# Operands of the attention scores copied through DRAM, and experts' rows addressed by packed registers

## The chip, the cores and the metric

The kernel runs on one core of a Trainium2 chip. The metric is the device time of one execution in microseconds (us). TensorE (PE, with its weight loads as PEld), VectorE (DVE), ScalarE (ACT), GpSimd (POOL) and SyncE (SP) each run a stream of instructions of their own and meet at semaphores; here SP issues nearly all DMA transfers, and POOL the indirect ones.

## What is computed

Four transformer layers on x of 16 sequences x 256 tokens x 128 features (4096 tokens), each with a residual:

```python
    x = x + _L0_attn_ref(_layernorm(x, axis=-1), ...
    x = x + _L0_ffn_ref(_layernorm(x, axis=-1), ...
```

Layers 0, 2 and 3 have an attention of 16 heads with 8 dimensions each (with a decay, a Gaussian bias, and relative positions); layer 1 has a state-space stage and a dense MLP. The second halves of layers 1, 2 and 3 are mixtures of experts: 8 experts of which a token takes 2, then 12 of which it takes 3, then 8 of which it takes 2. For layer 3:

```python
        top2_w, top2_idx = jax.lax.top_k(g, 2)
        hid = jax.nn.relu(jnp.einsum('bsh,ehf->bsef', h, W1))
        expert_out = jnp.einsum('bsef,efh->bseh', hid, W2)
        top2_out = jnp.take_along_axis(expert_out, top2_idx[..., None], axis=2)
        return jnp.sum(top2_out * top2_w[..., None], axis=2)
```

## The kernel before

The program runs its stages one after the other: a norm n0, attention a0, norm and MLP f0 of layer 0; state space and dense MLP; sparse experts m1; attention a2; experts m2; preparation of relative positions, attention a3, its tail; experts m3.

**Attention** (class `Attention`, used by a0, a2 and a3). The 16 sequences go one by one; inside, the loop is software-pipelined over 16 steps, one for each unit, a unit being two heads' scores of 128 queries against 256 keys. A step has a score product (L406, bf16, 48 rows deep, the operand `qk` in `keep`), a pass of DVE over the scores (L757 in a0, L575 and L880 in a2, L1175 in a3), an exponential on ACT (L509), transposes (L417), numerators split into two fp16 parts (L517 on ACT, L582 on DVE), and products with the values (L436). While sequence b is at its steps, PE, ACT and POOL prepare sequence b+1 in the gaps: projections from step 1 on (lines differ by stage), a split into three bf16 parts on POOL (L334, L348, L349) from step 3, and at steps 7 to 14 eight *selections*: six products each (L464) of a 0/1 matrix `select` with the parts, which bring each head's 8 dimensions and six part pairs to 48 rows, and one eviction on ACT (L526) into the operand buffer of the other parity. Before the loop, the first sequence's eight selections stand in the open. In a3, SP stores each unit's numerators to DRAM (L1088) and fetches a band of relative scores (L1080, four DMAs) for half of a sequence at units 5 and 13.

**Sparse experts** (`sparse_experts`, m1, m2 and m3). The 32 tiles of 128 tokens are routed in three spans of 8, 16 and 8 tiles. For a span, DVE finds each token's experts, ranks it among the tokens of its expert, pads each expert's count to whole blocks of 128 rows, and gives out slots. POOL scatters the tokens' rows into the DRAM buffer `dispatched` (L2002). Then blocks run one after the other: SP loads the block's expert's weights (L2025; the expert is read into a register, L2024), the rows (L2030) and stores the answers of an earlier block (L2034); PE turns the rows (L1797), multiplies up (L1806) and down (L1815); ACT or DVE apply the nonlinearity; DVE takes the result (L1965). When a span's blocks are stored, POOL gathers each tile's answers (L2011) and DVE adds them to x by weight (L1973). A span with K choices and E experts counts tiles x K + E blocks, so that the three stages have 88, 132 and 88. Rings hold 8 blocks of weights and rows and 4 of answers; SP runs the rows 3 blocks behind the weights, and a store 5 blocks behind the rows.

Both DRAM buffers are cleared once, by four DMAs that SP issues behind the loads of the weights at the program's start (16.9 MB).

## Time and profile before

| | us |
|---|---|
| median of 3 runs | 3771.53 (3767.41 to 3785.15) |
| the profiled execution | 3765.45 |
| its span in the profile | 3763.7 |
| attention a0, 35 to 715 | 680 |
| f0 with its norm, 715 to 851 | 136 |
| m1 (8 experts, 2 chosen), 1065 to 1343 | 278 |
| attention a2, 1366 to 2057 | 691 |
| m2 (12 experts, 3 chosen), 2083 to 2509 | 426 |
| attention a3, 2639 to 3357 | 718 |
| m3 (8 experts, 2 chosen), 3474 to 3764 | 290 |

The three attention stages are 2089 us of the span and the three sparse ones 994. The profile is one execution, taken by the hardware profiler. Start times are counted from the span's start. PEclk is the granted TensorE clock as a share of full speed: each moment has one of two levels, 0.5 and 1 (1.2 and 2.4 GHz), so a value between them is a mixture. A matmul's duration is modelled, so a busy PE need not be a PE at its peak. A row of a stretch lists its length and then the busy time of PE, PEld, DVE, ACT and POOL in this order, with the count of instructions. In the first group of rows below, the stretches from 464.06 and 481.72 are steps 0 to 6 and 7 to 14 of a0's eleventh sequence, and 683.02 begins step 7 of its last one; 1795.62 and 1812.55 are the same of a2's eleventh, 2025.00 step 7 of its last; 3111.27 and 3325.62 are step 7 of a3's eleventh and last. "A <- B" in the waits means that A sat idle until B's semaphore came.

### The profile page before, as it was taken

How to read it: one execution, taken by the hardware profiler on the slowest of the kernel's cores; microseconds unless marked ns; L12 is line 12 of the kernel's file. 1: busy time of each engine (PE TensorE's matmuls, PEld its weight loads, DVE VectorE, ACT ScalarE, POOL GpSimd, SP SyncE). 2: the span in 40 equal slices, each digit the busy share in tenths (PEclk: the TensorE clock that was granted, in tenths of full speed). 3: DMA queues.
4: the chain of work that ended last, by engine and by line, in shares of the span. 5: the costliest groups of instructions: out<-in, count | busy, mean ns of one | idle time of the engine just before them, and what ended most of it. 6: DMA issues, size and time to landing. Idle time of an engine off the chain costs nothing. (4 is left out here: it accounts for less than half of the span.)

```text
span 3763.7 us, 77407 instructions
## 1 busy us (share of the span) xinstructions
PE 2870.1 (76%) x20969; PEld 2101.9 (56%) x20969; DVE 2418.0 (64%) x8183; ACT 2045.7 (54%) x4794; POOL 1098.7 (29%) x1397
## 2 busy tenths in 40 slices
PE   5888888554757658888897588829788888887784
PEld 3555555332446536666665478725555555566684
DVE  5888888846364448888878522243588788788422
ACT  4666666402411148888886244413688787753121
POOL 2222222002044321111110550341544454510614
PEclk8667767555869958778775699969687777768897
DMA  6000000000037500000000487716333333354564
GB/s 247 1 0 0 0 0 0 1 0 1 0 98 201 163 27 2 1 1 0 0 1 1 147 227 200 212 35 281 94 88 89 95 89 90 94 102 87 172 181 130
DMA packets 368862, 297.01 MB, mean 79 GB/s; under 512 B 163046, under 2 KB 314956, under 8 KB 367588
## 3 DMA queue, kind: packets, MB, share of 16 engines
q1 hardware_dynamic: 354276, 264.85, 24.6%
q0 software_dynamic: 14336, 29.39, 2.6%
q8 instruction: 89, 1.46, 0.2%
q14 instruction: 161, 1.32, 0.1%
HBM read 168.55 MB, written 125.57 MB: 78 GB/s over the span
## 5 line engine op out<-in xcount | busy, mean ns | idle before, releaser
L509 ACT ACTIVATE scratch<-scratch 128x256 f32<-128x256 f32 x1536 | 696.0, 502 | 346.3 <-POOL scratch L698 165.0
L417 PE MATMUL bank<-ident,scratch 128*128 128x128 f32 x3072 | 668.5, 356 | 99.1 <-DVE scratch L582 78.8
L417 PEld LDWEIGHTS bank<-ident,scratch 128*128 128x128 f32 x3072 | 431.9, 177 | 336.3 <-issue 195.4
L582 DVE SCALAR_TENSOR_TENSOR scratch<-bank,scratch 128x512 f16<-128x512 f32 x768 | 524.4, 683 | 58.2 <-ACT scratch L517 36.1
L406 PE MATMUL bank<-keep 48*128 48x256 bf16 x1536 | 370.7, 332 | 24.0 <-DVE scratch L1175 10.7
L464 PE MATMUL bank<-scratch,select 128*128 128x256 bf16 x2304 | 378.5, 311 | 7.1 <-POOL scratch L349 7.1
L436 PEld LDWEIGHTS bank<-scratch 128*128 128x128 f16 x6144 | 297.7, 105 | 116.7 <-DVE scratch L588 77.7
L436 PE MATMUL bank<-scratch 128*128 128x27 bf16 (+1 forms) x6144 | 290.8, 180 | 67.3 <-DVE scratch L588 64.1
L2011 POOL DMA_INDIRECT scratch<-answers,scratch x224 | 212.1, 947 | 419.1 <-DMA answers<-scratch 257.0
L1806 PE MATMUL bank<-scratch,arena 128*128 128x128 f32 x2464 | 333.6, 279 | 0.0
L517 ACT ACTIVATE scratch<-bank 128x512 f16<-128x512 f32 x512 | 300.7, 587 | 58.5 <-PE bank L417 57.2
L1806 PEld LDWEIGHTS bank<-scratch,arena 128*128 128x128 f32 x2464 | 304.3, 194 | 0.1
L1815 PE MATMUL bank<-arena,scratch 128*128 x2112 | 287.2, 276 | 1.0 <-DVE scratch L1952 0.6
L863 ACT ACTIVATE scratch<-w_iota,scratch 128x256 f32<-128x256 f32 x512 | 275.9, 592 | 0.0
L334 POOL CAST scratch<-scratch 128x512 bf16<-128x512 f32 x192 | 102.7, 535 | 559.4 <-ACT scratch L839 498.2
L464 PEld LDWEIGHTS bank<-scratch,select 128*128 128x128 bf16 x2304 | 233.1, 110 | 55.5 <-issue 7.7
L1815 PEld LDWEIGHTS bank<-arena,scratch 128*128 128x128 f32 x2112 | 261.5, 193 | 1.5 <-issue 1.4
L757 DVE TENSOR_SCALAR scratch<-bank 128x512 f32<-128x512 f32 x256 | 176.1, 688 | 122.1 <-PE bank L406 107.7
L1853 ACT ACTIVATE scratch<-bank,arena 128x128 f32<-128x128 f32 x528 | 151.0, 368 | 186.2 <-PE bank L1806 185.1
L526 ACT ACTIVATE keep<-bank 128x512 bf16<-128x512 f32 x384 | 224.6, 585 | 50.6 <-PE bank L464 49.7
L2002 POOL DMA_INDIRECT dispatched<-keep,scratch x224 | 216.2, 965 | 114.6 <-issue 67.4
L575 DVE TENSOR_SCALAR scratch<-bank 128x512 f16<-128x512 f32 x256 | 175.5, 686 | 106.9 <-PE bank L417 90.2
(249 smaller groups left out, 4714.3 us busy)
## 6 DMA issues: line engine op xcount, KB each, us to landing
arena<-in_experts SPq DMA_DIRECT2D x176, 256.0 KB
numerators<-scratch SPq DMA_DIRECT2D x256, 168.0 KB
arena<-in_experts SPq DMA_DIRECT2D x132, 322.0 KB
relative_keys<-scratch SPq DMA_DIRECT2D x32, 832.0 KB, 3.5
scratch<-dispatched SPq DMA_DIRECT2D x308, 64.0 KB
answers<-scratch SPq DMA_DIRECT2D x308, 64.0 KB
arena<-relative_keys SPq DMA_DIRECT2D x128, 144.0 KB
scratch<-numerators SPq DMA_DIRECT2D x32, 312.0 KB, 3.6
```

The source lines that it names most:

```text
L406: ins = pe.matmul(self.b_score[u % 2][:, e * SEQ:(e + 1) * SEQ], self.qk[rows, 0, j, g, qt * P:(qt + 1) * P], self.qk[rows, 1, j, g, :], s ...
L417: ins = pe.transpose(self.b_tr[u % 2][:, (e * QT + kt) * P:(e * QT + kt + 1) * P], self.p[:, u % P_RING, e, self.pad + kt * P:self.pad + ( ...
L436: ins = pe.matmul(self.b_o[:, h * PARTS * VCOLS:h * PARTS * VCOLS + wide], self.pT[:, u % T_RING, n, (e * QT + kt) * P:(e * QT + kt + 1) * P],
L464: ins = pe.matmul(to[:, g * SEQ:(g + 1) * SEQ], m.select[:, which, part, first + g, :], self.parts[part][:, which * SEQ:(which + 1) * SEQ] ...
L509: ins = act.activation(self.p[:, u % P_RING, e, self.numbers], self.s[:, u % S_RING, e, :], ACT.Exp, bias=self.ext[:, u % S_RING, e:e + 1] ...
L517: act.activation(self.pT[:, u % T_RING, 0, :], self.b_tr[u % 2][:, :], ACT.Copy, scale=NUMERATOR_SCALE).then_inc(self.hi_ready, 1)
L526: act.activation(self.qk[:, which, j, first:first + 2, :].rearrange("p g n -> p (g n)"), bank()[:, :], ACT.Copy).then_inc(self.proj_free, 1)
L582: dve.scalar_tensor_tensor(self.pT[:, slot, 1, :], self.b_tr[u % 2][:, :], NUMERATOR_SCALE, self.pT[:, slot, 0, :], ALU.mult, ALU.subtract ...
L863: ins = act.activation(square[:, u % S_RING, e, :], w["iota"][:, :], ACT.Square, scale=width[:, j, qt, h:h + 1], bias=offset[:, j, qt, h:h ...
L1806: ins = pe.matmul(b_up[n % 2][:, c * P:(c + 1) * P], wring[:, slot, c * P:(c + 1) * P], xT[:, n % 2, :], start=True, stop=True)
L1815: ins = pe.matmul(b_out[n % 2][:, 0:D], hT[:, n % 2, c, :], wdown[:, ds(ex, 1), c * D:(c + 1) * D].rearrange("p e d -> p (e d)"), start=(c ...
L2002: pool.indirect_dma_start(xd, bass.IndirectOffsetOnAxis(ap=place_u[:, T, k:k + 1], axis=0), keep[:, T, :], None).then_inc(scattered[h], 16)
```

## The change

It has two parts.

**Attention.** The matrix `select`, its products and evictions are gone. Instead, once POOL has split q and k of sequence b+1, SP stores the parts at step 7 (q) and 8 (k) to a DRAM buffer `operand_rows` in three DMAs each, a part that is used several times being stored several times, and at steps 9 and 10 loads the 48 rows of every head group back by two DMAs each, with the layout of `qk`. PE waits for these loads ahead of a sequence's first score, POOL for the stores ahead of the next split. For the first sequence they stand ahead of the loop. In a3 all this goes through the same SP queue as the numerators and the bands, in the order unit's numerators, band, rows.

**Sparse experts.** The spans are 8, 8 and 16 tiles. Each expert has one region of 32 blocks in DRAM, so a partly filled block of one span is continued by the next, and the three stages have 71, 107 and 71 blocks. The DRAM slot and the expert of a block are packed into one word, expert x used + slot, which DVE computes and SP reads once; the expert comes by a division, the slot by the remainder, and the row loads and stores are addressed by register. Answers are gathered in four lists (16, 8, 4 and 4 tiles) and combined at up to one per 0.6 block. The routing is written with a scan instead of shifted sums. The buffers have 454 blocks each, and their clearing (12 DMAs, 59.5 MB) is issued by SP in f0.

```diff
-        self.select = self.sb("select", [P, 2, PARTS, GROUPS, P], BF16)
+        self.operand_rows = nc.dram_tensor("operand_rows", [2, D, len(Q_PARTS), SEQ], BF16).ap()
...
-Q_PARTS, K_PARTS = (0, 0, 1, 1, 0, 2), (0, 1, 0, 1, 2, 0)
+Q_PARTS, K_PARTS = (0, 0, 0, 1, 1, 2), (0, 1, 2, 0, 1, 0)
+RUNS = (((0, 3, 0, True), (3, 2, 1, True), (5, 1, 2, True)), ((0, 3, 0, False), (3, 2, 0, False), (5, 1, 0, False)))
...
-    RAW_AT, SPLIT_AT, SELECT_AT, PREPARE_AT = 1, 3, 7, 9
-    SELECTS = 2 * GROUPS // 2
+    RAW_AT, SPLIT_AT, ROWS_AT, LOAD_AT, PREPARE_AT = 1, 3, 7, 9, 9
...
-        def select(b, bank, n):
-
-            which, first = divmod(2 * n, GROUPS)
-            to = bank()
-            if n == 0:
-                pe.wait_ge(self.qk_split, b + 1)
-            for g in range(2):
-                for part in range(PARTS):
-                    ins = pe.matmul(to[:, g * SEQ:(g + 1) * SEQ], m.select[:, which, part, first + g, :],
-                                    self.parts[part][:, which * SEQ:(which + 1) * SEQ],
-                                    start=(part == 0), stop=(part == PARTS - 1))
-            ins.then_inc(self.proj_full, 1)
-
         def banks(b, j):
             bank = ProjectionBanks(self, pe, b, j, True)
-            return project(b, j, bank) + [lambda n=n: select(b, bank, n) for n in range(self.SELECTS)]
+            return project(b, j, bank)
...
-            pe.wait_ge(self.proj_free, self.taken(b, self.proj_steps))
+            for loaded in self.rows_loaded:
+                pe.wait_ge(loaded, 2 * 16 * (b + 1))
...
+    def store_rows(self, sp, b, which, first):
+
+        sp.wait_ge(self.qk_split, b + 1)
+        sp.sem_inc(self.sync_fence, 1)
+        if not first:
+
+            for loaded in self.rows_loaded:
+                sp.wait_ge(loaded, 2 * 16 * b)
+                sp.sem_inc(self.sync_fence, 1)
+        for row, count, part, same in RUNS[which]:
+            frm = self.parts[:, part:part + (1 if same else count), which, :]
+            sp.dma_start(self.m.operand_rows[which, :, row:row + count, :],
+                         frm.broadcast_to([P, count, SEQ]) if same else frm).then_inc(self.rows_stored[which], 16)
+
+    def load_rows(self, sp, b, j, half, scored):
+
+        for which in range(2):
+            sp.wait_ge(self.rows_stored[which], 16 * len(RUNS[which]) * (b + 1))
+            sp.sem_inc(self.sync_fence, 1)
+        if scored is not None:
+            sp.wait_ge(self.sc_full, scored)
+            sp.sem_inc(self.sync_fence, 1)
+        for which in range(2):
+            frm = self.m.operand_rows[which, :, :, :].rearrange("(g s d) n k -> s (d n) g k", s=2, d=HD)[half]
+            sp.dma_start(self.qk[HALF * half:HALF * half + DEPTH, which, j, :, :], frm).then_inc(self.rows_loaded[half], 16)
+
+    def sync(self, sp, each_unit=None):
+
+
+        def one(b, j, first, last):
+            for step in range(UNITS):
+                if each_unit is not None:
+                    each_unit(b, step, last)
+                if last:
+                    continue
+                for n in range(2):
+                    if step == self.ROWS_AT + n:
+                        self.store_rows(sp, b + 1, n, False)
+                    if step == self.LOAD_AT + n:
+                        self.load_rows(sp, b + 1, 1 - j, n, None if first else UNITS * b)
+
+        for n in range(2):
+            self.store_rows(sp, 0, n, True)
+        for n in range(2):
+            self.load_rows(sp, 0, 0, n, None)
+        self.sequences(sp, one)
...
-        def take_selected(b, j, bank, n):
-            which, first = divmod(2 * n, GROUPS)
-            act.activation(self.qk[:, which, j, first:first + 2, :].rearrange("p g n -> p (g n)"), bank()[:, :],
-                           ACT.Copy).then_inc(self.proj_free, 1)
...
+            def each_unit(b, u, last):
+                store(b, u)
+                if u == 5:
+                    band(b, 1)
+                if u == PAIRS + 5 and not last:
+                    band(b + 1, 0)
 
             band(0, 0)
-            A.sequences(sp, one)
+            A.sync(sp, each_unit)
...
-SPANS = (8, 16, 8)
+SPANS = (8, 8, 16)
...
+REGION = TOKENS // P
+REGION_LOG2 = 5
+GATHERED = (16, 24, 28, 32)
 W_RING, XB_RING, Y_RING, G_RING = 8, 8, 4, 8
 AHEAD = 3
-
-
-def blocks_of(experts, top):
-
-    return [tiles * top + experts for tiles in SPANS]
+GATHER_LAG, GATHER_PACE = 4, 0.6
...
+def full_blocks(tiles, experts, top):
+
+    return tiles * top - (experts - 1)
+
+
+def begun_blocks(tiles, experts, top):
+
+    return tiles * top + experts - 1
+
+
+def parts_of(experts, top):
+
+    ends = [full_blocks(FIRST_TILE[h] + SPANS[h], experts, top) for h in range(len(SPANS) - 1)]
+    ends.append(begun_blocks(TILES, experts, top))
+    return [end - start for start, end in zip([0] + ends, ends)]
+
+
+def used_blocks(experts, top):
+
+    return REGION * experts + parts_of(experts, top)[-1]
...
+            combined_at, at = [], 0.0
+            for _, _, end_, _ in answers:
+                at = max(at + GATHER_PACE, end_ + GATHER_LAG)
+                combined_at.append(at)
...
-                ex = sp.value_load(owner_i[0:1, h, b:b + 1], min_val=0, max_val=E - 1)
+                both[n] = sp.value_load(both_i[b:b + 1, h:h + 1], min_val=0, max_val=E * used - 1)
+                ex = both[n] // used
...
+            both = {}
+
+            def rows_at(buffer, n):
+                at = both[n] % used
+                return by_block(buffer)[ds(at, 1)].rearrange("n p d -> (n p) d")
...
-                sp.dma_start(xb[:, n % XB_RING, :], xd[n * P:(n + 1) * P, :]).then_inc(xb_full[n % XB_RING], 16)
+                sp.dma_start(xb[:, n % XB_RING, :], rows_at(xd, n)).then_inc(xb_full[n % XB_RING], 16)
...
-                sp.dma_start(yd[n * P:(n + 1) * P, :], y[:, n % Y_RING, :]).then_inc(y_stored[n % Y_RING], 16)
+                sp.dma_start(rows_at(yd, n), y[:, n % Y_RING, :]).then_inc(y_stored[n % Y_RING], 16)
...
-        dispatch_parts = [part.rearrange("(p r) d -> p (r d)", p=P) for buffer in (xd, yd)
-                          for part in (buffer[0:P * CLEARED], buffer[P * CLEARED:])]
+        rows_, at_once = P * used_blocks(L2_EXPERTS, 3), P * CLEARED
+        dispatch_parts = [buffer[a:min(a + at_once, rows_)].rearrange("(p r) d -> p (r d)", p=P) for buffer in (xd, yd)
+                          for a in range(0, rows_, at_once)]
...
+        def clear_dispatch(sp):
             sp.wait_ge(zeros_set, 1)
             for part in dispatch_parts:
                 sp.dma_start(part, areas["arena2"][:, 0:part.shape[1]]).then_inc(zeros_stored, 16)
```

On PE, in a0's steps in the first sequence, a selection of six products stood behind a step's eight value products:

```order
L436 MATMUL bank<-scratch 128x27
L436 MATMUL bank<-scratch 128x18
L464 MATMUL bank<-scratch,select 128x256 x6
L406 MATMUL bank<-keep 128x256 x2
L417 MATMUL bank<-ident,scratch 128x128 x4
L436 MATMUL bank<-scratch 128x27
```

The same place now, with L413, L424 and L443 for L406, L417 and L436:

```order
L443 MATMUL bank<-scratch 128x27
L443 MATMUL bank<-scratch 128x18
L413 MATMUL bank<-keep 128x256 x2
L424 MATMUL bank<-ident,scratch 128x128 x4
L443 MATMUL bank<-scratch 128x27
```

The six products of `select` are gone, and nothing stands in their place. On SP, which was empty in a0 and a2, the loop's body now holds for each sequence:

```order
L503 DMA operand_rows<-scratch 128x3x256
L503 DMA operand_rows<-scratch 128x2x256
L503 DMA operand_rows<-scratch 128x256
L503 DMA operand_rows<-scratch 128x3x256
L503 DMA operand_rows<-scratch 128x2x256
L503 DMA operand_rows<-scratch 128x256
L509 REGISTER_ALU
L512 ISA
L516 DMA keep<-operand_rows 48x8x256 x4
```

Three stores each of q and k and the four loads are the copies; each load is preceded by waits for the stores. In the sparse stages, one block on SP before:

```order
L2024 TENSOR_LOAD scratch
L2024 ISA x2
L2025 ISA
L2025 DMA arena<-in_experts 128x512
L2030 DMA scratch<-dispatched 128x128
L2034 DMA answers<-scratch 128x128
```

And now, with L2144, L2146, L2157 and L2161 for L2024, L2025, L2030 and L2034:

```order
L2144 TENSOR_LOAD scratch
L2144 ISA x2
L2146 ISA
L2146 DMA arena<-in_experts 128x512
L2157 ISA
L2157 DMA scratch<-dispatched 128x128
L2161 DMA answers<-scratch 128x128
```

One register instruction (the remainder) came ahead of the rows' load, and the one ahead of the weights' load now divides; the count of DMAs is the same.

## Rows read from the trace of the kernel before

**Rows 1.** Busy time by stretch: A:B length, engines' busy us (xcount), PEclk, DMA share, GB/s.
```profile
464.06:481.72 17.66, 17.00 (x109) 10.78 (x109) 13.51 (x42) 10.68 (x25) 4.08 (x11) 0.52 0.00 0
481.72:501.97 20.25, 17.62 (x164) 12.18 (x164) 17.44 (x54) 14.95 (x33) 4.82 (x14) 0.83 0.00 0
683.02:701.28 18.26, 15.78 (x116) 10.74 (x115) 16.90 (x53) 11.39 (x26) 1.54 (x8) 0.50 0.00 1
1795.62:1812.55 16.93, 16.33 (x120) 11.36 (x119) 13.44 (x42) 15.14 (x37) 6.16 (x9) 0.70 0.00 0
1812.55:1835.30 22.75, 20.27 (x167) 13.75 (x166) 18.73 (x62) 19.13 (x43) 0.00 (x0) 0.73 0.00 0
2025.00:2042.97 17.97, 16.42 (x118) 11.29 (x118) 16.42 (x53) 15.26 (x34) 0.00 (x0) 0.50 0.00 1
3111.27:3134.19 22.92, 20.64 (x167) 13.85 (x166) 19.73 (x67) 18.78 (x41) 9.39 (x7) 0.73 0.34 93
3325.62:3343.31 17.69, 16.60 (x118) 11.31 (x118) 16.27 (x61) 11.41 (x25) 0.00 (x0) 0.50 0.43 112
```

**Rows 2.** The page's costliest groups: line, names, count, busy us, mean ns, idle before.
```profile
L464 PE MATMUL bank<-scratch,select 128*128 128x256 bf16 x2304 | 378.5, 311 | 7.1 <-POOL scratch L349 7.1
```

**Rows 3.** Who waited for whom (us, times, longest), long stretches of a0, a2, a3.
```profile
DVE scratch L757 <- PE bank L406: 107.3, 87, 19.0
DVE scratch L575 <- PE bank L417: 87.8, 79, 2.7
DVE scratch L1175 <- DMA arena<-relative_keys: 61.3, 23, 23.5
```

**Rows 4.** Busy time by stretch: the block loops of m1, m2 and m3.
```profile
1104.20:1302.50 198.30, 149.20 (x1137) 133.98 (x1137) 85.94 (x293) 33.42 (x87) 79.80 (x84) 0.98 0.69 195
2134.30:2454.60 320.30, 276.66 (x2229) 254.24 (x2229) 88.02 (x314) 149.84 (x524) 121.57 (x129) 1.00 0.77 212
3513.10:3714.90 201.80, 180.31 (x1481) 168.76 (x1481) 55.85 (x206) 51.95 (x87) 79.74 (x84) 0.99 0.67 193
```

**Rows 5.** Timeline of SP's queue in m3: start, us, line, operation.
```profile
3600.54 0.35 SPq L2025 DMA_DIRECT2D arena<-in_experts  x1
3600.93 0.43 SPq L2030 DMA_DIRECT2D scratch<-dispatched  x1
3601.40 0.43 SPq L2034 DMA_DIRECT2D answers<-scratch  x1
3602.70 0.35 SPq L2025 DMA_DIRECT2D arena<-in_experts  x1
```

**Rows 6.** Who waited for whom, in m3's block loop.
```profile
PEld bank L1797 <- DMA scratch<-dispatched: 32.1, 56, 2.1
```

**Rows 7.** Busy time by stretch: from a0's last sequence into layer 1.
```profile
668.66:918.60 249.94, 121.87 (x546) 81.31 (x546) 155.18 (x486) 69.28 (x189) 33.88 (x49) 0.50 0.00 1
```

**Rows 8.** Timeline at the openings of a0 (PE) and a3 (SP, DVE).
```profile
46.03 8.34 PE L464 MATMUL bank<-scratch,select 128*128 128x256 bf16 x48 [4.01 <-POOL scratch L349]
55.06 0.40 PE L406 MATMUL bank<-keep 48*128 48x256 bf16 x4 [0.69 <-ACT keep L526]
...
2658.52 2.71 SPq L1080 DMA_DIRECT2D arena<-relative_keys  x4
...
2664.29 0.42 DVE L1175 CUSTOM_DVE_ANT_0 scratch<-bank,arena 128x256 f32<-128x256 f32 x1 [23.53 <-DMA arena<-relative_keys]
```

**Rows 9.** The page's DMA issues: names, queue, count, KB each, us to landing.
```profile
relative_keys<-scratch SPq DMA_DIRECT2D x32, 832.0 KB, 3.5
scratch<-numerators SPq DMA_DIRECT2D x32, 312.0 KB, 3.6
```

**Rows 10.** One line's instructions, 3716 to 3764 us: count, ns min/median/max, first and last start.
```profile
L2011 POOL DMA_INDIRECT scratch<-answers,scratch x23: 940/945/947, 3716.7 to 3744.2; - x23
```

**Rows 11.** Timeline of DVE at m3's routing.
```profile
3479.73 0.15 DVE L1893 TENSOR_TENSOR scratch<-scratch 128x16 f32<-128x16 f32 x1
```

**Rows 12.** DMA issues of the first 100 us, the last clear.
```profile
answers<-arena SPq DMA_DIRECT2D x1, 3328.0 KB, 40.5
```

More of the change, by code:

```diff
@@ L257, in __init__ @@
         self.fv = m.carve(QT * D)
-        self.parts = [half(2 * SEQ) for _ in range(PARTS)]
+        self.parts = half(PARTS * 2 * SEQ).rearrange("p (n w k) -> p n w k", n=PARTS, w=2)
         self.left_over = m.carve(2 * SEQ)
@@ L794, in _ @@
             A.gpsimd(pool)
+        @block.sync
+        def _(sp):
+            A.sync(sp)
         @block.tensor
@@ L1089, in store @@
                     .then_inc(p_stored[u % P_RING], 16)
-            def one(b, j, first, last):
-                for u in range(UNITS):
-                    store(b, u)
-                    if u == 5:
-                        band(b, 1)
-                    if u == PAIRS + 5 and not last:
-                        band(b + 1, 0)
+            def each_unit(b, u, last):
[4 more added lines that the diff above has]
+                    band(b + 1, 0)
             band(0, 0)
-            A.sequences(sp, one)
+            A.sync(sp, each_unit)
             for s in range(P_RING):
@@ L1343, with layer0_mlp @@
 QUANTIZE_LINKS = 11
-def layer0_mlp(nc, m, w, weights_ready, keep):
+def layer0_mlp(nc, m, w, weights_ready, keep, beside):
     name = "f0"
@@ L1365, in layer0_mlp, with _ @@
     with nc.Block() as block:
+        @block.sync
+        def _(sp):
+            beside(sp)
         @block.scalar
@@ L1706, in sparse_experts @@
     E, K, HT = experts, top, WIDEST
-    NBs = blocks_of(experts, top)
-    NB, blocks = max(NBs), sum(NBs)
+    NBs = parts_of(experts, top)
+    blocks = sum(NBs)
+    used = used_blocks(E, K)
+    assert max(NBs) <= P and REGION == 1 << REGION_LOG2
+    LISTS = len(GATHERED)
     first_block = [sum(NBs[:h]) for h in range(len(SPANS))]
@@ new lines, in route @@
+                link(ins)
+                dve.tensor_copy(place_u[:, tiles, :], place_).then_inc(place_ready, 1)
+                here = by_expert(cum)
+                last_part = h + 1 == len(SPANS)
+                if last_part:
+                    lists = LISTS
+                    dve.tensor_copy(counts[:, 0, :], carry)
+                    for n, tile in enumerate(GATHERED[1:]):
+                        ins = dve.tensor_tensor(counts[:, n + 1, :], carry, here[:, :, tile - 1 - FIRST_TILE[h]], ALU.add)
+                    link(ins)
+                else:
+                    lists = 1
+                    dve.tensor_tensor(base, base, here[:, :, HT - 1], ALU.add)
+                    link(dve.tensor_tensor(carry, carry, here[:, :, HT - 1], ALU.add))
+                    link(dve.tensor_copy(counts[:, 0, :], carry))
@@ new lines, in route @@
+                n_ = lists * E
+                by_list = lambda a: a[:, 0:n_].rearrange("p (s e) -> p s e", e=E)
+                link(dve.tensor_scalar(counts_i[:, 0:n_], flat(counts[:, 0:lists, :]), float(P - 1) if last_part else 0.0, None, ALU.add))
+                link(dve.tensor_scalar(counts_i[:, 0:n_], counts_i[:, 0:n_], -P, None, ALU.bitwise_and))
+                dve.tensor_copy(bound[:, 0, :], done_blocks)
+                link(dve.tensor_scalar(flat(bound[:, 1:1 + lists, :]), counts_i[:, 0:n_], 1.0 / P, None, ALU.mult))
```

194 lines of the change are left out of this document (106 added, 88 removed).

## The prediction

> **What bounds the kernel now.** I read the page's costliest groups first, then the busy time of each engine in short stretches, then the waits, and last the timeline of SP's queue where the experts run. The change touches two kinds of stage, each with its own limit, so each is read by itself.
>
> In the three attention stages (a0, a2, a3) a unit of one sequence is one step, sixteen to a sequence. Two engines are nearly full. In a0 the first seven steps of a mid sequence take 17.66 us, of which PE is busy 17.00 and DVE 13.51; the next eight take 20.25, PE 17.62, DVE 17.44 [rows 1]. In those eight the selection products of the next sequence stand: L464 holds PE for 378.5 us over the kernel [rows 2]. DVE's waits for PE in the long stretches are 107.3 us in a0 and 87.8 in a2 [rows 3]; a3 waits 61.3 us for its band from DRAM instead.
>
> In the sparse stages (m1, m2, m3) the block is the unit, and the loop's blocks follow each other at 198.30/87 = 2.28 us, 320.30/131 = 2.45 and 201.80/87 = 2.32 [rows 4] (88, 132 and 88 blocks, so one interval less each). PE is busy for 0.75, 0.86 and 0.89 of it. SP issues three DMAs a block, and from one weight load to the next its queue takes 3602.70 - 3600.54 = 2.16 us with no wait shown [rows 5]. PE waits for the rows that SP fetches: its weight loads 32.1 us in m3, 56 times [rows 6]. So SP's queue and PE lie within some 10% of each other, and SP is the one that runs late.
>
> **Attention: what the copies take away.** The trace holds the experiment already: the last sequence of each stage prepares no next one, so it has no selections and no projections. Its steps 7 to 14 take 18.26, 17.97 and 17.69 us where a mid sequence takes 20.25, 22.75 and 22.92 [rows 1]. In these steps the projections are over, so the difference is that of the selections with their eight evictions: 1.99, 4.78 and 5.23 us. Fifteen sequences of each stage have it: 30 + 72 + 78 = **180 us** off. The floor on the way down is DVE, which I assume stays as in the last sequence.
>
> **Attention: what is given back.** First the clock. In a0 the granted clock is 0.52 in steps 0 to 6 and 0.83 in steps 7 to 14, which hold the selections; in the last sequence, without them, it is 0.50 [rows 1], and from 668.66 on it stays at 0.50 for 250 us [rows 7]. So the dense selections are what brings PE to the upper of its two levels (2.4 GHz), and without them I expect the lower one (1.2 GHz) for most of these stages. The 18.26 us of the last sequence were reached at that lower level, so its half is paid for. Steps 0 to 6 of a2 are not: 16.93 us at 0.70, PE 16.33 busy with 120 products. At a0's level, 17.66 us with 109 products [rows 1], 120 would take 19.4 us, 2.5 more, times 15 = +38. The ends are 0 (the clock stays) and 16.33 x 0.70/0.52 = 22.0, i.e. 5.1 more, +76; I take 38 because a0's is the row of the same work at that clock.
>
> The Trainium skill says the same in one sentence that speaks against this change: in TensorE: Matmul & The Clock Gate, "Part 1: The HAM clock gate", the default state is throttled and activity releases the throttle. The trace agrees, with 0.83 beside selections and 0.50 without. By that rule alone the freed PE time would buy nothing where PE is the bound; that is the first rival below.
>
> Second the copies. A sequence now takes six stores and four loads on SP at steps 7 to 10. In a0 and a2 SP was idle. The nearest rows are the stores and loads of a3: issue 0.43 us for a simple row DMA [rows 5], 2.71/4 = 0.68 for a band load [rows 8], landing 3.5 us for a store to DRAM and 3.6 for a load from it [rows 9]. One trip is 6 x 0.43 + 3.5 + 4 x 0.68 + 3.6 = 12.4 us, from step 7 to the next sequence's first product at step 16, about 20 us. It is hidden in the loop by some 8 us; if the cover went, PE would wait at the first product of every sequence. In the three stage openings it is in the open, where 48 selections took from 46.03 to 55.06, 9.0 us [rows 8]: +3.4 each in a0 and a2, so +7. In a3 the stores stand on SP behind the first four band loads, which end at 2658.52 + 2.71 = 2661.23; the copies land 12.4 us later, at 2673.6, where DVE now begins at 2664.29 [rows 8]: +9. In the loop of a3, SP holds the numerators' stores and the band loads too; the next band is fetched at step 13, and steps that are shorter give it less lead. Besides the opening's 23.53 the wait for it is 61.3 - 23.5 = 38 us [rows 3, 8]. I add 1 us a sequence, +15; the ends are 0 and 78, all that a3 gains.
>
> Attention: -180 + 38 + 7 + 9 + 15 = **-111 us**.
>
> The Trainium skill prices a DMA's fixed part at about 2.0 us, most of it the receipt from the target memory (DMA: Bandwidth & Descriptors, "Anatomy of one DMA"). By it the trip would be 9.3 us instead of 12.4, and the landings of 3.5 and 3.6 us here are above it; the sum goes by the landings.
>
> **Sparse stages: what goes.** Padding by span is replaced by one region of 32 blocks for each expert, so the three stages walk 71, 107 and 71 blocks instead of 88, 132 and 88. At today's pace 17 x 2.28 + 25 x 2.45 + 17 x 2.32 = **139 us** off. The tails shrink too. In m3, 23 gathers follow from 3716.7 to 3744.2, at 1.25 us each [rows 10], after the last block. Now the tiles are answered in four lists, with the last list four tiles: by the pace in the code about 11 gathers of m1 and m3 are left at the last block instead of 24, and 15 of m2 instead of 36. That is 13 x 1.25 = 16 and 21 x 1.25 = 26, less some 3 us in each for the last store, which older gathers hid: 13 + 23 + 13 = **49 us** off.
>
> **Sparse stages: what is added.** A block's slot and expert now come in one word, and SP divides for the expert and takes the remainder for the rows. Beside the divide, which stands where a product stood, the order shows one more register instruction a block, and the row load and store get their address from a register. No division is in the trace. The gap from the end of the answers' store to the next weight load, 3601.83 to 3602.70, is 0.87 us [rows 5]; it holds the read of the word and three register instructions, some 0.2 each. A register-addressed weight load takes 0.35, the two row DMAs 0.43 [rows 5]. The ends: 0.08 us less a block (the row load gets as cheap and the new instruction is hidden), 249 x -0.08 = -20; and 0.87 more, +217. I take +0.15, one such instruction less a part of the cheaper DMAs: **+37**. The routing's first part gets some ten more small DVE operations ahead of the first scatter, of 0.15 us as the one at 3479.73 [rows 11], with their links 2 us a stage: +6. The later parts are routed under running blocks.
>
> Sparse: -139 - 49 + 37 + 6 = **-145 us**.
>
> **At no cost.** The clearing of the two dispatch buffers moves from n0 to f0 and grows from 16.9 to 59.5 MB, since 32 blocks for each of 12 experts are kept. The last of the four clears of now landed 40.5 us after its issue [rows 12], so 3.5 times as much takes some 143 us. f0 and the stage behind it show a DMA share of 0.00 [rows 7], f0 alone lasts from 715 to 851 us, 136 us, and m1, the first to need it, starts 215 us after f0 ends. Without that cover it would cost 143 us. Nothing else is on SP there. The load of the selection matrices (1.5 MB) goes, hidden behind the first stage.
>
> **Sum.** 3765.45 (the profiled execution, span 3763.7 and 1.75 around it) - 111 - 145 = 3509. The median of the runs shown lies 6 us above that execution, so I predict 3515.
>
> **Rivals.**
> *The clock takes the gain.* PE stays at the lower level and becomes the bound of each attention stage: a0 gains nothing, a2's 72 meet the 76, a3, which waits for its band in the first steps anyway, keeps 78 less the band's 15, and the openings' 16 are paid: attention 0 + 4 - 63 + 16 = -43. For it: PE at 17.00 of 17.66. Against: steps 7 to 14 of the last sequences were shorter at 0.50 [rows 1]. It gives 3765 - 43 - 145 + 6 = 3583.
> *DVE alone sets the pace.* The clock and the band keep up, so 38 and 15 are not given back, and SP's register work hides behind PE: 3515 - 53 - 37 = 3425. For it: DVE's waits for PE, 107.3 and 87.8 us [rows 3], would go whole. Against: the granted clock of 0.50.
> *SP becomes the bound of the blocks.* A division as long as the whole gap of 0.87 us puts the pace at about 3.1 us: +217 instead of +37, 3695; at half of that 3605. For it: SP has 2.16 of 2.28 to 2.45 us filled already. Against: register instructions that are there cost a fraction of the gap.
> *Slower than before: the copies come late.* If stores to DRAM and loads back queue up (the loads wait on SP for the landing of all six stores, and in a3 the band loads and numerators stand behind them), PE waits at the first product of all 45 following sequences. The 256 us gained are lost at 256/45 = 5.7 us of wait each, so from a trip of 12.4 + 8 + 5.7 = 26 us on, twice what the rows make it; at 30 us it gives 3515 + 45 x 9.6 = 3947. Against: landings of 3.5 us, and a DMA share of 0.00 in a0 and a2.
> *It doesn't do what it says:* clears that reach past 1065 us would delay m1, for which they would have to run at under half the rate shown.
>
> **Chances.** Forecast 0.60 (3440 to 3570); clock 0.13; DVE alone 0.12; SP bound 0.11; late copies 0.03; clears 0.01. The range 3400 to 3630 reaches to the second and the first rival and takes in SP's cost up to half the gap above the forecast. A measurement here can tell about 0.5%, 19 us, from no change: faster 0.95, same 0.02, slower 0.03.
>
> **What would show it.** In the profile after: L464 and L526 gone, steps 7 to 14 of mid sequences near 18 us, and a granted clock near 0.5 over a0; steps 0 to 6 of a2 at 19; no wait of PE for the operands' loads except in the openings; DVE of a3 starting 9 us later against its stage; 249 blocks; SP's distance between weight loads 2.2 to 2.4 us; about 11 gathers behind the last block of m1 and m3; clears landed before 900 us. It is wrong if PE's clock in the attention stages stays above 0.7, if the blocks' pace goes past 2.7 us, or if PE waits for the loads in the loop.

## The result and the profile after

The changed kernel takes 3561.11 us (median of 4 runs, 3556.67 to 3567.13) where the kernel before takes 3770.36: a ratio of 0.9439, with a 95% interval of 0.941 to 0.9467. By the medians that is 209 us less, by the ratio 211. Every later run also has its ratio to the kernel before, measured beside it; what two kernels differ by in us is taken from these ratios. The profiled execution, the slowest of the four, has a span of 3565.3 us, 198.4 less than before. The prediction was 3515 us in a range of 3400 to 3630: the sign and the range held, but the gain was 46 us smaller than forecast.

Where it came from is seen in the busy time by stage, here of the changed kernel (a0; norm and f0; m1; a2; m2; a3; m3; the columns are those of [rows 1]):

```profile
35.00:690.00 655.00, 555.69 (x3844) 367.69 (x3844) 543.40 (x1669) 387.38 (x867) 145.31 (x400) 0.64 0.19 39
690.00:826.00 136.00, 64.89 (x193) 43.55 (x193) 73.02 (x221) 16.31 (x32) 4.91 (x8) 0.50 0.82 351
1044.00:1279.00 235.00, 139.31 (x999) 126.38 (x999) 111.23 (x505) 31.16 (x79) 121.96 (x128) 0.84 0.57 160
1302.00:1987.00 685.00, 616.50 (x4064) 424.24 (x4064) 549.65 (x1730) 522.00 (x1187) 98.10 (x144) 0.53 0.18 37
2013.00:2364.00 351.00, 242.33 (x1895) 224.99 (x1895) 122.08 (x550) 126.23 (x437) 183.42 (x192) 0.88 0.67 187
2493.00:3200.00 707.00, 593.04 (x3937) 403.30 (x3938) 569.87 (x1922) 497.64 (x1106) 348.67 (x272) 0.52 0.51 127
3319.00:3565.00 246.00, 169.05 (x1283) 157.45 (x1283) 86.65 (x434) 45.07 (x78) 122.15 (x128) 0.84 0.58 166
```

Against the table of before, a0 goes from 680 to 655, a2 from 691 to 685, a3 from 718 to 707: 42 us from the attention half. m1 goes from 278 to 235, m2 from 426 to 351, m3 from 290 to 246, with the unrounded starts 163 us. State space and dense MLP (826 to 1044, before 851 to 1065) take some 4 us more: PE is busy 126.65 us there instead of 121.76, at a mean clock of 0.66 instead of 0.68. So the sparse half gave more than the 145 us of the prediction, and the attention half 42 instead of 111. The mean granted clock of the three attention stages is given as 0.64, 0.53 and 0.52. The 0.64 of a0 is too high. The first entry of the clock in this profile stands at 179.1 us, and ahead of it the column reads 1.00, though the transposes take as long there as at the lower level. Their lines in three stretches, from 95 to 135, from 453 to 462 (clock 1.00) and from 490 to 570 us (clock 0.50), with the time of one in ns (min/median/max):

```profile
L424 PE MATMUL bank<-ident,scratch x64: 417/421/473, 95.7 to 132.8; 128*128 128x128 f32 x64
L424 PE MATMUL bank<-ident,scratch x16: 272/273/329, 452.7 to 460.3; 128*128 128x128 f32 x16
L424 PE MATMUL bank<-ident,scratch x128: 417/421/473, 490.9 to 568.6; 128*128 128x128 f32 x128
```

From 179.1 us on, a0's mean is 0.54.

The steps of single sequences in the changed kernel: a0, steps 7 to 14 and 15 to 0; a2, steps 0 to 6 and 7 to 14, and 7 to 14 of its last sequence; a3, steps 7 to 14 of a mid and of the last one:

```profile
463.85:482.12 18.27, 15.81 (x117) 10.74 (x116) 16.94 (x53) 11.40 (x26) 4.79 (x14) 0.50 0.43 86
482.12:487.58 5.46, 4.40 (x31) 3.06 (x31) 4.55 (x15) 3.37 (x9) 0.78 (x3) 0.50 0.00 0
1731.42:1751.37 19.95, 19.95 (x121) 13.80 (x120) 13.66 (x42) 15.72 (x38) 6.15 (x9) 0.50 0.28 66
1751.37:1770.43 19.06, 16.59 (x119) 11.30 (x118) 17.60 (x57) 15.22 (x34) 0.00 (x0) 0.50 0.11 14
1955.46:1973.43 17.97, 16.43 (x118) 11.30 (x118) 16.43 (x53) 15.26 (x34) 0.00 (x0) 0.50 0.00 1
2961.18:2980.54 19.36, 16.62 (x119) 11.31 (x118) 16.94 (x61) 14.88 (x33) 9.40 (x7) 0.50 0.78 184
3168.14:3186.25 18.11, 16.59 (x118) 11.31 (x118) 16.27 (x61) 11.40 (x25) 0.00 (x0) 0.50 0.42 109
```

In a0 the eight steps that held the selections take 18.27 us at a clock of 0.50, as the last sequence of before did (18.26, [rows 1]). In this sequence of a2, PE is busy in all of steps 0 to 6: 19.95 of 19.95 us, where before 16.33 of 16.93 were busy at 0.70. Steps 7 to 14 of a2 and a3 are 1.1 and 1.3 us longer than in the last sequences, though neither has a selection any more.

Over the fourteen middle sequences (2 to 15) of each profiled execution the starts of the score products give these means, in us; the two kernels with idle products are explained below:

| stage, kernel | step 0 | 1 to 6 | 7 to 14 | 15 | sequence |
|---|---|---|---|---|---|
| a0 before | 1.22 | 16.39 | 20.36 | 3.02 | 40.99 |
| a0 changed | 1.79 | 15.42 | 18.26 | 3.69 | 39.15 |
| a0 idle products in 7 to 14 | 1.21 | 16.34 | 20.39 | 3.00 | 40.94 |
| a0 idle products in 9 to 12, 14 | 1.26 | 16.08 | 19.73 | 2.75 | 39.81 |
| a2 before | 1.23 | 16.26 | 22.04 | 2.59 | 42.12 |
| a2 changed | 1.78 | 17.25 | 19.06 | 3.42 | 41.53 |
| a2 idle products in 7 to 14 | 1.10 | 16.77 | 22.45 | 2.15 | 42.47 |
| a3 before | 1.10 | 17.71 | 22.35 | 2.21 | 43.37 |
| a3 changed | 1.79 | 17.32 | 19.37 | 3.50 | 41.98 |
| a3 idle products in 7 to 14 | 1.10 | 18.03 | 20.70 | 2.30 | 42.12 |

The copies land as the DMA issues on the profile's page show (count, KB each, us to landing), the clears beside f0:

```profile
keep<-operand_rows SPq DMA_DIRECT2D x192, 192.0 KB, 4.3
answers<-arena SPq DMA_DIRECT2D x5, 5120.0 KB, 100.1
operand_rows<-scratch SPq DMA_DIRECT2D x96, 192.0 KB, 2.1
```

The block loops of the sparse stages, to be held against [rows 4], and SP's queue in m3, against [rows 5]:

```profile
1084.80:1250.30 165.50, 120.36 (x916) 108.64 (x916) 73.98 (x253) 26.83 (x70) 85.49 (x90) 0.97 0.68 192
2062.20:2330.10 267.90, 222.07 (x1804) 206.15 (x1804) 76.90 (x282) 120.86 (x424) 136.63 (x145) 0.99 0.78 213
3359.10:3528.50 169.40, 149.28 (x1192) 138.82 (x1192) 49.60 (x183) 41.80 (x70) 85.74 (x91) 0.98 0.66 188
```

```profile
3502.45 0.34 SPq L2146 DMA_DIRECT2D arena<-in_experts  x1
3503.01 0.33 SPq L2157 DMA_DIRECT2D scratch<-dispatched  x1
3503.44 0.37 SPq L2161 DMA_DIRECT2D answers<-scratch  x1
3504.62 0.33 SPq L2146 DMA_DIRECT2D arena<-in_experts  x1
```

PE is busy for 0.73, 0.83 and 0.88 of the loops (before 0.75, 0.86 and 0.89), at about the same clock. SP's weight loads follow each other at 2.17 us in this one turn, as at 2.16 in the one of before. One line's instructions (count, ns min/median/max) show what a division costs, here L2146 (weights) and L2157 (rows) of the changed kernel in m1, and after them L2025 of the kernel before:

```profile
L2146 SPq FUSED_REGOPS  x65: 85/87/87, 1081.5 to 1239.1; - x65
L2146 SPq DMA_DIRECT2D arena<-in_experts x66: 332/333/1648, 1080.0 to 1239.3; - x66
...
L2157 SPq FUSED_REGOPS  x69: 72/75/78, 1080.4 to 1243.0; - x69
```

```profile
L2025 SPq FUSED_REGOPS  x82: 42/42/42, 1104.0 to 1291.4; - x82
```

The division with its product takes 87 ns where the product alone took 42, the remainder 75; the row DMAs fell to 0.33 and 0.37 us, from 0.43 [rows 5]. By their first and last turn of rows, the blocks follow at 2.34, 2.52 and 2.39 us (m1, m2, m3), against 2.27, 2.44 and 2.31 by the same count before.

### The profile page after: what moved, and what is told of

Its sections match the earlier page's. It is cut to its first block and busy times, and to the rows that moved or that the text cites. A ratio compares the mean times of both kernels' runs of the same rounds, so it can differ in the third digit from the quotient of the medians.

```text
span 3565.3 us, 70512 instructions
## 1 busy us (share of the span) xinstructions
PE 2737.2 (77%) x17730; PEld 1978.2 (55%) x17730; DVE 2380.0 (67%) x8156; ACT 1817.9 (51%) x4276; POOL 1096.7 (31%) x1397
## 3 DMA queue, kind: packets, MB, share of 16 engines
q8 instruction: 75, 1.23, 0.2%
## 5 line engine op out<-in xcount | busy, mean ns | idle before, releaser
L424 PE MATMUL bank<-ident,scratch 128*128 128x128 f32 x3072 | 829.3, 423 | 101.3 <-DVE scratch L620 84.7
L424 PEld LDWEIGHTS bank<-ident,scratch 128*128 128x128 f32 x3072 | 536.8, 212 | 414.3 <-ACT scratch L552 207.2
L413 PE MATMUL bank<-keep 48*128 48x256 bf16 x1536 | 452.0, 396 | 65.8 <-issue 52.4
L443 PEld LDWEIGHTS bank<-scratch 128*128 128x128 f16 x6144 | 332.3, 113 | 111.9 <-DVE scratch L626 57.4
L443 PE MATMUL bank<-scratch 128*128 128x27 bf16 (+1 forms) x6144 | 309.2, 186 | 40.2 <-DVE scratch L626 36.4
L1887 PE MATMUL bank<-scratch,arena 128*128 128x128 f32 x1992 | 272.1, 280 | 0.0
L1220 DVE CUSTOM_DVE_ANT_0 scratch<-bank,arena 128x256 f32<-128x256 f32 x512 | 193.9, 415 | 83.4 <-PE bank L413 45.2
L1887 PEld LDWEIGHTS bank<-scratch,arena 128*128 128x128 f32 x1992 | 248.5, 196 | 0.2 <-DVE scratch L2063 0.2
L1896 PE MATMUL bank<-arena,scratch 128*128 x1708 | 233.8, 277 | 1.0 <-DVE scratch L2069 0.6
L189 PE MATMUL bank<-ident,scratch 128*128 128x128 f32 x256 | 71.4, 434 | 191.5 <-DVE scratch L160 189.3
L1896 PEld LDWEIGHTS bank<-arena,scratch 128*128 128x128 f32 x1708 | 213.3, 194 | 1.5 <-issue 1.4
L926 DVE CUSTOM_DVE_ANT_0 scratch<-bank,scratch 128x256 f32<-128x256 f32 x512 | 194.5, 416 | 18.2 <-PE bank L413 9.4
```

Of the source, the lines that this page charges most:

```text
L413: ins = pe.matmul(self.b_score[u % 2][:, e * SEQ:(e + 1) * SEQ], self.qk[rows, 0, j, g, qt * P:(qt + 1) * P], self.qk[rows, 1, j, g, :], s ...
L424: ins = pe.transpose(self.b_tr[u % 2][:, (e * QT + kt) * P:(e * QT + kt + 1) * P], self.p[:, u % P_RING, e, self.pad + kt * P:self.pad + ( ...
L443: ins = pe.matmul(self.b_o[:, h * PARTS * VCOLS:h * PARTS * VCOLS + wide], self.pT[:, u % T_RING, n, (e * QT + kt) * P:(e * QT + kt + 1) * P],
L926: ins = dve.tensor_tensor_reduce(A.s[:, slot, e, :], A.b_score[u % 2][:, e * SEQ:(e + 1) * SEQ], square[:, slot, e, :], 1.0, 3.0e38, ALU.a ...
L1887: ins = pe.matmul(b_up[n % 2][:, c * P:(c + 1) * P], wring[:, slot, c * P:(c + 1) * P], xT[:, n % 2, :], start=True, stop=True)
L1896: ins = pe.matmul(b_out[n % 2][:, 0:D], hT[:, n % 2, c, :], wdown[:, ds(ex, 1), c * D:(c + 1) * D].rearrange("p e d -> p (e d)"), start=(c ...
```

## The experiments

**The two halves alone.** `attn_only` is the attention half with before's sparse stages, `sparse_only` the other.

> The attention half alone: operands by DMA through DRAM, sparse stages as before (88, 132, 88 blocks, clearing at the start). Theory (PE at its lower clock becomes the bound of the attention stages): the stages a0, a2, a3 take the same time as in the changed kernel, 42 us less than before in all, so about 3728 us. Rival (the clearing and the copies of the changed kernel disturb each other, or the shortfall lies in an interplay of both halves): the attention half alone gives more, up to the 111 us of the prediction, about 3660.

> The sparse half alone: 71, 107 and 71 blocks, packed words, clearing in f0; attention with selections as before. Theory: the three sparse stages gain 163 us as in the changed kernel, so about 3608 us. Rival (part of the sparse gain comes from the attention half, for instance from the freed ACT or the clock): less than 150 us, above 3620.

The edits against the changed kernel are the diff above taken back in `sparse_experts`, the clearing and the host's arrays for the first, and in `Attention` for the second:

```diff
-SPANS = (8, 8, 16)
+SPANS = (8, 16, 8)
```

```diff
-            return project(b, j, bank)
+            return project(b, j, bank) + [lambda n=n: select(b, bank, n) for n in range(self.SELECTS)]
```

Measured: the sparse half 3610.18 us, a ratio of 0.9581 (0.9555 to 0.9608), -158 us. It stands by itself, as the theory said. The attention half 3752.14 us, 0.9946 (0.9922 to 0.9971), only -20. Together 178 of 211. For the attention half neither the theory nor the rival held: the clearing and the copies do disturb each other, but in the half alone, which gave less and not more. The opening of a0 (what comes ahead of its loop) shows where, first SP's stores and then PE's first score:

```profile
46.05 25.12 SPq L503 DMA_DIRECT2D operand_rows<-scratch  x6
...
81.60 0.61 PE L413 MATMUL bank<-keep 48*128 48x256 bf16 x4 [39.53 <-issue]
```

Issuing the six stores took 25.12 us instead of 3.0, and the first score came at 81.60 instead of 57.39. The old clearing (16.9 MB) had been issued 13 us before. The next run moves it and nothing else.

> The attention half with the clearing of the 308-block buffers (16.9 MB) moved to f0, all else as in the attention half alone. Theory (in the attention half alone the first sequence's stores queued behind the clearing, and its first score came at 81.60 instead of 57.39): the first score comes at about 57.4 again and the time falls by 24 us against the attention half alone, so that the two halves add up to the changed kernel. Rival (the halves do not add up for another reason): no more than 5 us less.

```diff
-            sp.wait_ge(zeros_set, 1)
+        def clear_dispatch(sp):
+            sp.wait_ge(zeros_set, 1)
...
+            beside(sp)
```

Measured: 3723.16 us, 0.9877 (0.9847 to 0.9907), -46, with the stores issued in 3.01 us and the first score at 57.49. So it was the clearing: moving it to f0 is not a detail of the sparse half, the copies need it. The halves now add up: 46 + 158 = 204 of 211.

**Are the copies hidden?** An eighth of the bytes, with all DMAs and waits kept:

> The changed kernel with copies of an eighth of the bytes from the third sequence of each stage on: stores of 16 of 128 rows and loads of one of eight head groups, with the same number of DMAs and waits; the scores of the other head groups then use stale operands. Theory (the copies are hidden): the same time as the changed kernel within 0.5%. Rival (the copies' transfers slow the attention stages, through their landing or through the band loads of a3): 20 us less or more, above all in a3.

```diff
-            sp.dma_start(self.m.operand_rows[which, :, row:row + count, :],
+            n_ = P if all_rows else 2 * HD
+            frm = frm[0:n_]
+            sp.dma_start(self.m.operand_rows[which, 0:n_, row:row + count, :],
...
+            g_ = GROUPS if all_rows else 1
```

Measured: 3556.44 us, 0.9433 (0.9407 to 0.946), as the changed kernel's 0.9439. As the theory said, the bytes cost nothing in the loop; the shortfall is not there. (The copies' number and their waits stayed, so this run says nothing of them.)

**Is it the clock?** The changed kernel with idle products where the selections had stood:

> The changed kernel with six idle products (bf16, 128x256, result unused) in each of steps 7 to 14 of every sequence, where the selections had stood; no evictions wait for them. Theory (the lower clock is what costs): the granted clock rises in these steps as it did before, the steps 15 and 0 fall from 3.7 + 1.8 to about 3.0 + 1.2 us and those after step 7 stay where they are since DVE bounds them: 1 to 2 us a sequence less, 45 to 90 us in all, about 3500. Rival (PE time is the bound at either clock, and the idle products cost what the selections cost): slower than the changed kernel, 3600 or more.

> The same idle products in steps 0 and 7 to 15. Theory (lower clock): the clock stays up until the projections begin, and each sequence loses one more us than with steps 7 to 14 alone; about 3470. Rival (PE time): slower than the kernel with products in steps 7 to 14 by what twelve more products take, some 2 us a sequence, 3690.

```diff
+                if 7 <= step < 15:
+                    for n in range(FILL):
+                        pe.matmul(self.b_proj[0][:, 0:2 * P], fill_with[:, 0:P], fill_with[:, :], start=True, stop=True)
```

The edit shown is that of the first; the second has `step == 0 or 7 <= step < UNITS`. Both add a wait for the next projections' evictions at step 7, on which PE shows no idle time.

Measured: 3599.93 us (0.9539) and 3599.44 us (0.9539), both 38 us slower than the changed kernel. My theory had the clock right and the sum wrong. For the second kernel its rival (3690) failed as well: in a0 its twelve further products made steps 15 and 0 1.09 us longer than in the first kernel, but steps 1 to 6 fell from 16.34 to 15.13. The stretches of the first one, steps 7 to 14 and 15 to 0 of a0, then of a2:

```profile
481.83:502.15 20.32, 17.72 (x164) 12.21 (x164) 17.40 (x54) 12.06 (x28) 4.89 (x14) 0.83 0.38 77
502.15:506.60 4.45, 2.98 (x32) 2.16 (x31) 3.86 (x14) 2.88 (x8) 0.78 (x3) 0.92 0.00 0
1784.23:1806.28 22.05, 20.42 (x167) 13.69 (x166) 18.21 (x60) 15.28 (x33) 0.00 (x0) 0.73 0.21 36
1806.28:1809.68 3.40, 3.09 (x33) 2.28 (x33) 3.09 (x10) 2.05 (x6) 0.00 (x0) 1.00 0.00 0
```

The clock is back at 0.83 and 0.92, and steps 15 and 0 fall from 5.46 to 4.45 us in a0 and from 5.21 to 3.40 in a2. But steps 7 to 14 rise to 20.32 and 22.05. The table shows that a0 is the kernel before again, step for step, without the evictions of the selections. So in a0 and a2 the selections had cost what their products cost PE, and their evictions nothing that shows. In a3 the kernel before took 1.7 us more in steps 7 to 14 (22.35 against 20.70); that may be the evictions, but no run removes them alone. Part of their cost the products had paid back by the clock they raised.

> The changed kernel with six idle products in each of steps 9 to 12 and 14 only, where the kernel with them in steps 7 to 14 showed no longer step than the changed one. Theory (the idle products cost in steps 7, 8 and 13, at the moment when the clock is still low or another engine's work falls there, and the lower clock costs in steps 15 and 0): steps 7 and 8 as in the changed kernel (3.68 and 1.78), 15 and 0 at 3.0 and 1.2, so about 1.2 us a sequence less, 55 us in all, about 3505. Rival (the gap between clock and PE work closes either way): between the changed kernel and the one with products in steps 7 to 14, 3560 to 3600.

Against the first of the two kernels with idle products:

```diff
-                if 7 <= step < 15:
+                if 9 <= step < 13 or step == 14:
```

Measured: 3569.86 us, 0.9468 (0.944 to 0.9496), 11 us slower than the changed kernel at its centre. Steps 7 to 14 and 15 to 0 of a0:

```profile
470.99:490.40 19.41, 16.65 (x146) 11.38 (x145) 17.43 (x54) 12.03 (x27) 4.82 (x14) 0.75 0.40 81
490.40:494.83 4.43, 2.96 (x32) 2.13 (x31) 3.82 (x14) 2.87 (x8) 0.78 (x3) 0.93 0.00 0
```

Steps 15 and 0 gain one us again, and the first steps with idle products lose as much: step 9, where the clock is still low, is 3.03 us instead of 1.78 in the mean. In the mean a sequence is 0.66 us longer in a0 and 0.12 in a2, and 0.25 shorter in a3 (41.73). The rival held: in none of the three kernels did the clock give back more than the products cost that raised it.

**The opening of a3.** The rows on SP ahead of the band loads:

> The changed kernel with a3's first six stores and four loads issued ahead of the first band loads on SP. Theory (the opening's 9.5 us are the queue order on SP): DVE's first pass starts 9 us earlier against the band's issue, and the kernel takes some 9 us less than the changed one. Rival (the landing of the band sets the start anyway): no gain.

```diff
-            band(0, 0)
-            A.sync(sp, each_unit)
+            A.sync(sp, each_unit, lambda: band(0, 0))
```

SP's queue and DVE's first pass in the changed kernel:

```profile
2512.39 2.72 SPq L1126 DMA_DIRECT2D arena<-relative_keys  x4
2515.23 3.19 SPq L503 DMA_DIRECT2D operand_rows<-scratch  x6
2520.09 2.48 SPq L516 DMA_DIRECT2D keep<-operand_rows  x4
...
2527.70 0.42 DVE L1220 CUSTOM_DVE_ANT_0 scratch<-bank,arena 128x256 f32<-128x256 f32 x1 [33.06 <-PE bank L413]
```

From the band's issue to DVE it is 15.31 us, where it was 5.77 [rows 8]. With the rows first, the band is issued at 2502.39 and DVE starts at 2507.96, 5.57 us later. The kernel takes 3544.08 us, 0.9394 (0.9364 to 0.9423), 17 us less than the changed one, where the theory had 9. Counted from a3's first projection, DVE starts 9.7 us earlier, so the opening explains some 10 of them; a2, which this edit doesn't touch, lasted 665 instead of 674 us from its first to its last instruction in the two profiled executions, so the rest may be the spread of a2. The intervals of the two ratios overlap; that the order on SP costs these 10 us rests on the start of DVE.

**Is SP the bound of the blocks?** One run makes SP's share of a block longer, one shorter.

> The changed kernel with slot and expert of a block read as two words, without division and remainder: one more word read with its range test (0.27 + 0.15 us and the gaps), less 0.05 us for the division and 0.03 for the remainder, so SP's queue takes some 0.40 us a block more. Theory (SP's queue is the bound of the blocks): the pace rises by about 0.35 us, 249 blocks, 85 to 100 us slower, about 3650. Rival (PE and the loop of rows, products and stores are the bound, and SP has room): less than 30 us slower.

```diff
-                both[n] = sp.value_load(both_i[b:b + 1, h:h + 1], min_val=0, max_val=E * used - 1)
-                ex = both[n] // used
+                both[n] = sp.value_load(slot_i[b:b + 1, h:h + 1], min_val=0, max_val=used - 1)
+                ex = sp.value_load(expert_i[b:b + 1, h:h + 1], min_val=0, max_val=E - 1)
```

> The changed kernel without the range test of the word read on SP (two instructions of 0.15 and 0.02 us with their gaps a block, some 0.2 us). Theory (SP's queue is the bound): about 0.15 to 0.2 us a block less, 35 to 50 us, about 3520. Rival (PE is the bound): within 10 us of the changed kernel.

```diff
-                both[n] = sp.value_load(both_i[b:b + 1, h:h + 1], min_val=0, max_val=E * used - 1)
+                both[n] = nc.values_load(both_i[b:b + 1, h:h + 1], engines=[mybir.EngineType.SP], ...
```

Two words: 3650.61 us, 0.9682 (0.966 to 0.9704), 92 slower than the changed kernel; the blocks at 2.73, 2.86 and 2.74 us, 0.34 to 0.39 more for some 0.40 more on SP. So the theory held. Without the range test: 3550.82 us, 0.9409 (0.9381 to 0.9438), 11 us less, near the rival's 10, and with an interval that overlaps the changed kernel's; the blocks at 2.25, 2.46 and 2.26, 0.06 to 0.13 less for 0.2 less on SP. In the loops of the profiled executions that is 22 us, of which a2 and a3, longer by 6 us in this one, took some back. PE's waits for rows (us, times, longest) in the changed kernel, with two words, and without the test:

```profile
PE bank L1878 <- DMA scratch<-dispatched: 114.2, 145, 9.5
```

```profile
PE bank L1878 <- DMA scratch<-dispatched: 199.5, 210, 9.4
```

```profile
PE bank L1878 <- DMA scratch<-dispatched: 97.0, 128, 9.5
```

SP is the bound in one direction only. What lengthens its queue is paid nearly in full; of what shortens it, a third to two thirds arrives in the blocks' pace. What limits the blocks next (PE, or the loop of rows, products and stores) no run here tells.

**Both gains at once.**

> Both at once: a3's first rows ahead of its band loads, and no range test on SP. They lie in different stages, so what each gives should add: 17 us from the first and what the kernel without the range test gives; theory 3500 to 3510, rival 3535 to 3545.

Measured: 3527.07 us, 0.9356 (0.9333 to 0.9379), 31 us less than the changed kernel and the fastest of all, with an interval clear of the changed kernel's. It lies between the theory's 3500 to 3510 and the rival's 3535 to 3545, which still hung on the kernel without the range test; by what the two runs gave, 17 + 11 = 28 were to be had.

## Why the prediction was right or wrong

**Attention, the selections' worth: wrong in a2 and a3.** The prediction took 1.99, 4.78 and 5.23 us a sequence from the difference between a mid and the last sequence. By the means it was 2.10, 2.98 and 2.98 in steps 7 to 14. a0 held. In a2 and a3 the step "the projections are over, so the difference is that of the selections" failed: the last sequence also has no preparation of a next one on DVE. In a2 it stands in step 11 of the mid sequences, counted by the starts of the score products, and that step takes 2.47 us there and 1.78 in the last one:

```profile
1760.41 0.18 DVE L934 TENSOR_SCALAR scratch<-scratch 128x64 f32<-128x64 f32 x1
1760.63 0.35 DVE L935 RECIPROCAL scratch<-scratch 128x32 f32<-128x32 f32 x1
1761.02 0.18 DVE L936 TENSOR_SCALAR scratch<-scratch 128x32 f32<-128x32 f32 x1
```

The changed kernel, which has no selections, still shows the difference: 19.06 against 17.97 in a2, 19.36 against 18.11 in a3 (of what a3's consists, no run shows). The mid sequences that I took were also longer than the mean (22.75 against 22.04, 22.92 against 22.35). In all the step was too large by 15 x (1.80 + 2.25) = 61 us, of the 69 by which the attention half missed its 111; the rest is in what was given back, where two errors nearly cancel, as follows.

**Attention, the clock: right in kind, one place left out.** The clock fell to the lower level as forecast, in a0 too (0.54 from its first entry on). It still rose in steps 1 to 5 of some sequences of a0: four of them took 37.7 to 37.9 us, those without a rise 39.8 to 40.0. Steps 0 to 6 of a2 with all of PE busy took 19.95 us for the 19.4 forecast in that sequence; in the mean they took 1.54 us more than before, 23 us for the 38. But steps 15 and 0 had no term: at the lower clock they take 1.24, 1.38 and 1.98 us more (a0, a2, a3), 15 x 4.60 = 69 us. In the last sequence there is no step 15 that leads into a next one, so the proxy couldn't show it. That idle products in steps 7 to 14 bring these steps back to about their old length or below it (4.21, 3.25 and 3.40 us, before 4.24, 3.82 and 3.31) together with the clock shows the cause. Steps 1 to 6 made up for part: in the mean a2 lost 0.99 and a0 and a3 gained 0.97 and 0.39, in all 5 us less, where the prediction had only its 38 more. The parts close: -15 x 8.06 + 69 - 5 + 14 for the openings = -43, against 42 measured. (All this is one execution; a2 alone varies by 15 us between kernels that have the same code for it, see the last section.)

**Attention, the copies: right in kind.** PE shows no wait for them in the loop. The openings of a0 and a2 cost 2.3 and 2.6 us more (3.4 forecast for each), that of a3 9.5 (9 forecast). The trip, from the first store's issue to the first score, was 57.39 - 46.14 = 11.25 us in a0 for 12.4: stores landed in 2.1 us, loads in 4.3, not 3.5 and 3.6. The Trainium skill gives about 2.0 us as a DMA's fixed part, in a section on the DMAs that GpSimd issues (DMA: Bandwidth & Descriptors, "Anatomy of one DMA"). These are issued by SP; the stores' 2.1 us lie near that figure, the loads' 4.3 don't. The band's growing wait, 15 us, didn't come: outside the opening it is 34.6 us for the 38 of before.

**Sparse: right, SP's price too high.** 249 blocks; fewer blocks and the slower pace together 119 us, for 139 - 37 = 102. The pace rose by 0.07 to 0.08 us, not 0.15: division and remainder add 0.045 + 0.075 = 0.12 us, and the cheaper row DMAs take 0.10 + 0.06 = 0.16 off. What raised the pace isn't settled: SP's distance in the turn shown is unchanged, and that the gathers with their combines now fall into fewer blocks is a guess that no run tests. The tails gave 11.5, 21.4 and 11.8 us, 45 for 49, with 14 gathers at the end of m3 for the 11 forecast, the first of them starting 0.8 us before the last block's products end:

```profile
L2131 POOL DMA_INDIRECT scratch<-answers,scratch x14: 940/944/1012, 3529.6 to 3545.9; - x14
```

Routing cost 1 us for 6.

**Clears: right.** Their last transfers end some 860 us into the span, and m1 starts at 1044. What the prediction didn't say is that at its old place even the old clearing, of 16.9 MB, holds up the first copies by 24 us.

**Rivals.** The clock took part of the gain, as the first rival had it, but most of that in steps 15 and 0, and a0 kept 25 us where the rival left it none. The rival with DVE alone as the limit needed a clock that keeps up, and it didn't. A longer queue on SP does slow the blocks, but a division is cheap. The copies didn't come late.

**The sum.** That 3561 lies within the forecast's 3440 to 3570 is in part luck: the attention half missed its sum by 69 us, and the sparse half gave 18 more than its own.

## What to carry to other kernels

A last iteration that lacks a piece of work is a good proxy for a kernel without it only after everything else that it lacks has been listed, and steps that it doesn't have must be priced from elsewhere. Work taken from TensorE can lower its granted clock: price the steps that hold none of the removed work at the lower level too, and don't count on idle products to buy the clock back: here the first steps that held them, still at the lower level, cost what they gave. Where the clock's column reads 1.00 at a profile's start, hold the time of one product there against the same product later on. When a transfer joins the start of a stage, look at what is still in the DMA engines, not only at the queue that issues it.

## What the runs showed that I had not expected

A division with a product takes SP's sequencer 87 ns, the product alone 42. The kernels with 48 and with 60 idle products a sequence were equal to 1 us (3599.93 and 3599.44). Six stores of 768 KB in all took 25.12 us to issue behind a clearing of 16.9 MB and 3.0 without it. And a2, with the same code in eight kernels, lasted between 662 and 677 us from its first to its last instruction, with the difference in steps 1 to 6 (16.35 to 17.47 us in the mean); this spread is as large as some effects here. In the changed kernel the clock rises and falls inside these steps; that its moments make the spread is likely but not shown.
